# Two cross attention stages run as one sequence of 64 half tiles, with the value product turned round on four column tiles

### Which function is being tuned?

```python
x = x + _L0_attn_ref(_layernorm(x), ...)
x = x + _L0_xattn_ref(_layernorm(x), ctx_1024, mask, Wq, bq, Wk, bk, Wv, bv)   # stage "xa"
x = x + _L0_ffn_ref(_layernorm(x), ...)
x = x + _L1_attn_ref(_layernorm(x), ...)
x = x + _L1_xattn_ref(_layernorm(x), ctx_1024, ctx_1024, Wq, Wk, Wv, Wo)       # stage "xb"
x = x + _L1_ffn_ref(_layernorm(x), ...)

# both: 16 heads of 32, 77 context rows
q, k, v = heads(x @ Wq.T), heads(ctx @ Wk.T), heads(ctx @ Wv.T)
scores = einsum('bhqd,bhkd->bhqk', q, k) / sqrt(32)
# xa: scores += (1 - mask) * -10000;   xb: scores = where(k <= q, scores, -inf)
probs = softmax(scores, axis=-1)
out = einsum('bhqk,bhkd->bhqd', probs, v)       # xb: then out @ Wo.T
```

### Which lines change?

The loop over chunks is written out as one sequence of 64 half tiles with the same lags everywhere: turning the probabilities 2 steps behind the scores, the value product 3 steps behind, and from step 6 on an output tile every second step. Three x chunks are held where there were two. The value product has v (and then a block of 32 ones) as the stationary operand and the turned probabilities as the moving one; it writes values and denominators, both as features by rows, in four column groups of 32 of TensorE. VectorE takes the reciprocal of the 128 x 256 denominators and multiplies. For "xb" this is what the output projection wants, so L963 and L875 go; for "xa" the tile is turned back by four transposes, and VectorE adds x (before, GpSimd did). In "xb" the mask is added only in the first tile of each batch, and VectorE subtracts the maximum straight from PSUM, where GpSimd did it. x and the identity are loaded first, and v is computed in banks 6 and 7.

```diff
@@ -631,195 +631,293 @@
 
     HB = H // 2
     U = 2 * TJ
-    LT, LV = 2, 3
-    LF = 3 if wo is None else 2
-    q_steps = [LF + TJ + (m if wo is None else m // 2) for m in range(KD)]
-    STEPS = U + LV if wo is None else U + 7
+    G = NC * U
+    NT = NC * TJ
+    LT, LV, LO = 2, 3, 6
     W4 = 4 * SK
+    XR = 3
     scale = 1.0 / float(np.sqrt(HD))
     biased = bq is not None
+    gated = wo is not None
...
-        v1 = st.sb("v1", [SK, B, H, HD + 1])
+        v_s = st.sb("v", [SK, B, D])
+        ones = st.sb("ones", [SK, HD])
...
-        rec = st.sb("rec", [P, 2, HB])
+        rec = st.sb("rec", [P, 2, 2 * P])
         pT = st.sb("pT", [SK, 2, HB, P])
-        o = st.sb("o", [P, 2, TJ, D])
+        oT = st.sb("oT", [P, 2, KD, P])
...
+        part = lambda c, t: c * TJ + t + 1
+        masked = lambda g: not gated or (g // U) % CB == 0 and (g % U) // 2 == 0
+        adds = lambda g: sum(1 for i in range(g + 1) if masked(i))
+        turn_step = lambda c, t: (c - 1) * U + 1 + t
+        q_step = lambda c, m: (c - 1) * U + 5 + m // 2 * 2
...
+            for c in range(NC):
+                if not gated and c + 2 < NC:
+                    sp.wait_ge(add_done, (c + 1) * U)
+                    st.plain(sp)
+                    load_mask(c + 2)
+                sp.wait_ge(y_done, part(c, TJ - 1))
                 st.plain(sp)
-                sp.dma_start(mask[:, p], chunk_rows(mask_d, c)).then_inc(mask_in[p], 16)
-
-            def main(c, p):
-                sp.wait_ge(*y_done(c))
-                st.plain(sp)
-                sp.dma_start(chunk_rows(x_out, c), y[:, p]).then_inc(stored.sem, 16)
-
-            over_chunks(sp, NC, front, main)
-            sp.wait_ge(*stored(NC - 1))
+                sp.dma_start(chunk_rows(x_out, c), y[:, c % 2]).then_inc(stored[c % 2], 16)
+                if c + 3 < NC:
+                    load_x(c + 3)
...
+            def score(g):
+                c, u = g // U, g % U
+                dve.wait_ge(s_mm, g + 1)
+                if g >= 4:
+                    dve.wait_ge(p_mm, g - 3)
+                s3 = s_sb[:, g % 4]
+                raw = ps[:, 0:2, 0:W4].rearrange("p m (h s) -> p m h s", h=4)
+                s4 = s3.rearrange("p (m h) s -> p m h s", m=2)
+                if masked(g):
+                    if not gated:
+                        dve.wait_ge(mask_set, c + 1)
+                    elif g == 0:
+                        dve.wait_ge(mask_in[0], 16)
+                    row = mask[:, c % 2 if not gated else 0, u // 2]
+                    dve.tensor_tensor(s4, raw, row.unsqueeze(1).unsqueeze(1).to_broadcast([P, 2, 4, SK]), ALU.add).then_inc(add_done, 1)
+                    dve.wait_ge(add_done, adds(g))
+                if g >= 2:
+                    dve.wait_ge(sub_done, g - 1)
+                if masked(g):
+                    dve.tensor_reduce(mx[:, g % 2], s3, AX.X, ALU.max).then_inc(max_done, 1)
+                else:
+                    dve.tensor_reduce(mx[:, g % 2].rearrange("p (m h) -> p m h", m=2), raw, AX.X, ALU.max).then_inc(max_done, 1)
+                if gated:
+                    dve.wait_ge(max_done, g + 1)
+                    top = mx[:, g % 2].rearrange("p (m h) -> p m h", m=2).unsqueeze(3).to_broadcast([P, 2, 4, SK])
+                    dve.tensor_tensor(s4, s4 if masked(g) else raw, top, ALU.subtract).then_inc(sub_done, 1)
+
+            def evict(v):
+                T, half = v // 2, v % 2
+                dve.wait_ge(pv_mm, v + 1)
+                if v >= 2:
+                    dve.wait_ge(o_done, v - 1)
+                dve.reciprocal(rec[:, half], ps[:, 4, 2 * P:]).then_inc(rec_done, 1)
+                dve.wait_ge(rec_done, v + 1)
+                if half == 0 and T >= 2:
+                    dve.wait_ge(o_mm, T - 1)
+                dve.tensor_tensor(oT[:, T % 2, 2 * half:2 * half + 2, :].rearrange("p k t -> p (k t)"), ps[:, 4, 0:2 * P], rec[:, half],
+                                  ALU.mult).then_inc(o_done, 1)
...
+            for g in range(G + LO + 2):
+                c, u = g // U, g % U
+                if g > LO and (g - 1 - LO) % 2 == 0 and (g - 1 - LO) // 2 < NT:
+                    add_rows((g - 1 - LO) // 2)
+                if g < G:
+                    score(g)
+                    if u < TJ and c + 1 < NC:
+                        normalise(c + 1, u)
+                if 0 <= g - LV < G:
+                    evict(g - LV)
+                if g < G and u == U - 1:
+                    if c + 1 < NC:
+                        ready_mask(c + 1)
+                    if c + 2 < NC:
+                        stats(c + 2)
...
+            def score(g):
+                c, u = g // U, g % U
+                j, half = u // 2, u % 2
+                pe.wait_ge(q_done, part(c, 2 * half + 1))
+                if g:
+                    if gated:
+                        pe.wait_ge(sub_done, g)
+                    else:
+                        pe.wait_ge(add_done, g)
+                for mm in range(2):
+                    m = 2 * half + mm
+                    i = pe.matmul(ps[:, mm, 0:W4], qT[:, c % 2, m, j * P:(j + 1) * P], kblk[:, c // CB, m, :], start=True, stop=True)
+                i.then_inc(s_mm, 1)
...
+            def read(v):
+                b, half = v // (U * CB), v % 2
+                pe.wait_ge(pT_done, v + 1)
+                if v:
+                    pe.wait_ge(o_done, v)
+                for part_of in range(2):
+                    for k in range(2):
+                        at = (2 * part_of + k) * P
+                        for h in range(4):
+                            head = half * HB + 4 * k + h
+                            w = ones[:, :] if part_of else v_s[:, b, head * HD:(head + 1) * HD]
+                            i = pe.matmul(ps[h * HD:(h + 1) * HD, 4, at:at + P], w, pT[:, v % 2, 4 * k + h, :], start=True, stop=True)
+                i.then_inc(pv_mm, 1)
+
+            def put(T):
+                pe.wait_ge(o_done, 2 * T + 2)
+                if gated:
+                    n = wide_at["out", T]
+                    if n >= 2:
+                        pe.wait_ge(*freed(wide, n - 2))
+                    for k in range(KD):
+                        i = pe.matmul(ps[:, 6 + n % 2, :], oT[:, T % 2, k, :], wo_s[:, k, :], start=k == 0, stop=k == KD - 1)
+                else:
+                    n = side_at["out", T]
+                    pe.wait_ge(*freed(side, n - 1))
+                    for k in range(KD):
+                        i = pe.transpose(ps[:, 5, k * P:(k + 1) * P], oT[:, T % 2, k, :], ident[:, :])
+                i.then_inc(o_mm, 1)
...
-                    v = u - LV
-                    if 0 <= v < U:
-                        pe.wait_ge(*pT_done(c, v + 1))
-                        pe.wait_ge(*o_done(c, v))
-                        for h in range(HB):
-                            i = pe.matmul(ps[:, 4, h * (HD + 1):(h + 1) * (HD + 1)], pT[:, v % 2, h, :],
-                                          pick(v1, b)[:, (v % 2) * HB + h, :], start=True, stop=True)
-                        i.then_inc(pv_mm.sem, 1)
...
+            for g in range(G + LO + 1):
+                if g < G:
+                    score(g)
+                if 0 <= g - LT < G:
+                    turn_p(g - LT)
+                for c in range(1, NC):
+                    for t in range(TJ):
+                        if turn_step(c, t) == g:
+                            turn(c, t)
+                if 0 <= g - LV < G:
+                    read(g - LV)
+                for c in range(1, NC):
                     for m in range(KD):
-                        if more and u == q_steps[m]:
-                            project_q(c + 1, 1 - p, m)
-                    if wo is not None and u >= 8 and u % 2 == 0 and (u - 8) // 2 < TJ:
-                        j = (u - 8) // 2
-                        pe.wait_ge(*oT_done(c, j + 1))
-                        if j >= 2:
-                            pe.wait_ge(*y_done(c, j - 1))
-                        elif more:
-                            pe.wait_ge(*q_done(c + 1))
-                        for k in range(KD):
-                            i = pe.matmul(ps[:, 6 + j % 2, :], oT[:, j % 2, k, :], wo_s[:, k, :], start=k == 0, stop=k == KD - 1)
-                        i.then_inc(wo_mm.sem, 1)
-                    if wo is not None and u >= 6 and u % 2 == 0 and (u - 6) // 2 < TJ:
-                        j = (u - 6) // 2
-                        pe.wait_ge(*o_done(c, 2 * j + 2))
-                        if j:
-                            pe.wait_ge(*oT_done(c, j))
-                        elif more:
-                            pe.wait_ge(*f.xT_done(c + 1))
-                        for k in range(KD):
-                            i = pe.transpose(ps[:, 5, k * P:(k + 1) * P], o[:, p, j, k * P:(k + 1) * P], ident[:, :])
-                        i.then_inc(oT_mm.sem, 1)
-
-            over_whole(pe, NC, first, main)
+                        if q_step(c, m) == g:
```

(247 more changed lines are left out.)

161 lines of the change are left out of this document (35 added, 126 removed).

### What did one profiled run look like?

How to read it: one execution, slowest core, us unless ns; L and a number is a source line. 1 busy time by engine, 2 the same in 40 slices (tenths; PEclk the granted TensorE clock), 3 DMA queues, 4 the chain that set the end, 5 groups by cost and what they waited for, 6 DMA issues and landing times. The chain is left out here.

```text
span 6051.2 us, 75900 instructions
## 1 busy us (share of the span) xinstructions
PE 5511.8 (91%) x25424; PEld 2859.8 (47%) x25424; DVE 2560.9 (42%) x4175; ACT 1684.1 (28%) x2196; POOL 1241.9 (21%) x888
## 2 busy tenths in 40 slices
PE   9999979979999899799977888748999999999999
PEld 4444456644445444444434555533444444444444
DVE  3252334344443232455522333364555555455554
ACT  1010023322211100333312222113434444444443
POOL 1010023311112000000021111142333333333333
PEclk9999989989999899999988889759999999999999
DMA  1010011131012222889861000229878764854546
GB/s 52 16 41 7 17 61 45 37 93 37 16 28 70 89 104 83 211 196 216 179 232 68 30 30 30 82 77 339 282 257 278 247 229 148 281 180 155 175 155 229
DMA packets 440922, 771.64 MB, mean 128 GB/s; under 512 B 68082, under 2 KB 210934, under 8 KB 440260
## 3 DMA queue, kind: packets, MB, share of 16 engines
q1 hardware_dynamic: 379588, 725.35, 36.4%
q0 software_dynamic: 34304, 44.13, 3.8%
q10 hardware_dynamic: 26880, 0.19, 0.3%
HBM read 577.27 MB, written 116.79 MB: 115 GB/s over the span
## 5 line engine op out<-in xcount | busy, mean ns | idle before, releaser
L2527 PE MATMUL ex_ps<-ex_w,ex_xT 128*64 128x512 f32 x5376 | 1228.2, 599 | 15.9 <-DVE ex_w L2411 15.8
L2411 DVE COPY ex_w<-ex_shelf 128x4096 f32 x336 | 770.4, 2293 | 518.6 <-PE ex_ps L2527 378.3
L2462 ACT ACTIVATE ex_w<-ex_shelf 128x4096 f32 x168 | 607.8, 3618 | 1044.9 <-PE ex_ps L2543 1010.2
L2527 PEld LDWEIGHTS ex_ps<-ex_w,ex_xT 128*64 128x64 f32 x5376 | 373.6, 137 | 652.6 <-issue 610.1
L2543 PE MATMUL ex_ps<-ex_w,ex_hT 128*64 128x256 f32 x5376 | 610.5, 380 | 5.5 <-ACT ex_hT L2478 3.8
L2381 POOL DMA_INDIRECT out<-ex_y,ex_ix_out x168 | 288.2, 1716 | 1176.2 <-DVE ex_ix L2399 800.2
L2543 PEld LDWEIGHTS ex_ps<-ex_w,ex_hT 128*64 128x64 f32 x5376 | 389.4, 137 | 270.4 <-issue 99.9
L2364 POOL DMA_INDIRECT ex_x<-moe_xn,ex_ix x168 | 410.2, 2442 | 96.6 <-issue 50.4
L1288 PE MATMUL ff_ps<-ff_w,ff_hT 128*128 128x512 f32 x768 | 347.7, 596 | 0.8 <-DVE ff_w L1170 0.8
L1445 PE MATMUL pr_ps<-pr_w,pr_xT 128*128 128x512 f32 x768 | 337.5, 597 | 5.1 <-DMA pr_bias<-L_attn_bq 5.1
L1243 ACT ACTIVATE ff_gT<-ff_ps,ff_bet,ff_gam 128x128 f32<-128x128 f32 x384 | 144.3, 460 | 457.4 <-PE ff_ps L1296 457.3
(11 more groups left out here) (269 smaller groups left out, 7365.8 us busy)
## 6 DMA issues: line engine op xcount, KB each, us to landing
ex_shelf<-L_ffn_w SPq DMA_DIRECT2D x128, 2048.0 KB
ex_shelf<-L_ffn_wo SPq DMA_DIRECT2D x64, 2048.0 KB
cv_gt<-cv_g SPq DMA_DIRECT2D x320, 128.0 KB, 3.4
cv_vt<-cv_v SPq DMA_DIRECT2D x256, 128.0 KB, 4.2
ff_x<-x SPq DMA_DIRECT2D x16, 1024.0 KB
at_low<-x SPq DMA_DIRECT2D x8, 1024.0 KB
x<-at_acc SPq DMA_DIRECT2D x8, 1024.0 KB, 4.2
xa_x<-x SPq DMA_DIRECT2D x8, 1024.0 KB
```

What stands on the lines that cost most here:

```text
L2411: dve.tensor_copy(w_s[n][:, :], pick(shelf[n], buf)).then_inc(w_set[n].sem, 1)
L2462: act.activation(w_s[2][:, :], pick(shelf[2], buf), ACT.Copy).then_inc(w_set[2].sem, 1)
L2527: mm = pe.matmul(ps[q * G:(q + 1) * G, which, 0:FQ], xT[:, p % 2, k, :], wu[which][:, k, q * FQ:(q + 1) * FQ], start=k == 0, stop=k == KD - 1)
```

### How long did it take before?

| what | value |
|---|---|
| the kernel's time, median | 6044.27 us |
| the profiled execution: its own time / its span | 6053.26 / 6051.2 us |
| busy over the span: PE, DVE, ACT, POOL | 91%, 42%, 28%, 21% |
| stage xa, window 900 to 950 us: PE, DVE, ACT, POOL busy | 46.17, 21.56, 17.45, 16.18 us of 50; clock 0.97 |
| stage xb, window 3740 to 3760 us: PE busy | 10.24 us of 20; clock 0.74 |
| PE at the full clock in a run of half tiles: scores (L921) / turning probabilities (L928) / value product (L939) | 1.28 / 1.04 / 1.87 us |
| PE turning 128 rows of x (L208) / one quarter of the q projection or one tile's output projection (L904, L953) | 0.60 / 3.68 us |
| DVE, mean: mask add (L782) / maximum (L788) / reciprocal of 8 (L799) / multiply 256 (L803) | 800 / 795 / 208 / 424 ns |
| DVE, mean: y out of PSUM (L811, only xb) / normalise a tile (L192) / statistics of a tile (L165) | 692 / 540 / 679 ns |
| ACT, mean: exp (L863) / probabilities to SBUF (L858) | 717 / 1018 ns |
| POOL: subtract (L736) | 1.22 to 1.48 us each |
| a 128-column matmul of 512 elsewhere (L1445) | x768, 337.5 us busy |

### Faster or slower?

The edit saved 4.0% of the run time.

The kernel takes 5801.15 us (median of 4 runs, 5797.62 to 5807.77) beside 6042.18 us before on the same chips: ratio 0.9602, 95% interval 0.9586 to 0.9619, so 241 us or 4.0% faster. The profiled execution has a span of 5802.2 us, 249 less than that of before. All but 4 us of it lie in the two changed stages.

| us | xa | xb |
|---|---|---|
| before: head / first to last score / tail / stage | 56.8 / 393.4 / 20.2 / 470.3 | 59.8 / 570.8 / 38.0 / 668.6 |
| after: head / first to last score / tail / stage | 48.5 / 332.8 / 25.8 / 407.1 | 48.7 / 408.0 / 29.7 / 486.3 |
| gained | 63.2 | 182.2 |

The account below looks back on a forecast made before the run. The prediction took TensorE to bound both stages, with VectorE longer in steps without projection after the change. It summed 6044 - 5 (xa's head) - 120 (xb: 115 in chunks, 5 at the head) = 5920 us, range 5835 to 5985.

Parts of the forecast that it names:

- TensorE bounds both stages: Both stages: TensorE is the limit; an xa chunk takes 51 us, an xb chunk 78 with drains and load waits.
- The value product: Each half tile: 32 instructions of 128 columns in four column groups cost 0.9 to 1.7 us, taken as 1.4, against 1.87.
- the strongest way to end slower: Value product: column groups don't overlap for pairs of passes, 3.4 us instead of 1.7, 128 times; 6120 us; slower at 0.06.
- The reciprocal: VectorE, each half tile: 6 ns an element, so 256 elements take about 1.8 us instead of 0.2.
- a cheap one: Both stages: a cheap reciprocal would instead give about 5860 us.
- The failed step: Steps without projection: VectorE's 4.4 to 5.4 us exceeds PE's 3.8, and the single output bank keeps both in lock step.
- the bare steps of xb: xb's chunk: two bare steps at 5.4 us each, in a chunk of near 60 us against 78.
- That xa would gain nothing in its loop: xa's chunk: six steps at 4.9 us and two projection steps at 10.4, 50 us, so only some 5 at the head.
- The heads: Start of each stage: some 5 us gained in xa and 5 in xb.

### Why was the prediction wrong?

The forecast was 5920 us, in a range from 5835 to 5985, with 120 us gained in xb and 5 in xa; measured were 5801 us, 182 and 63.

The main cause of the gain is that the constant lags and the early loads keep TensorE, which bounds both stages, at work: its idle time between first and last score fell from 125 to 24 us, and its clock rose from 0.97 and 0.91 to 1.00. With all of the change but the value product the kernel took 5885.6 us, 162 of the 241 us, 19 of these at the stages' heads (from a stage's first load to its first score). The second cause is the value product on four column groups, whose PE time fell from 247 to 165 us. On top of the rest it gave the other 81 us, all of them in xb; up to 15 of them may come from where the run with the old product turns its output.

Point by point:

- TensorE bounds both stages, and xb loses to drains and to a late x: right. With the new product, putting the drains back (the pipeline empties after every chunk) cost 85 us in xb, and the late load on top of them another 51.
- The value product was put between 0.9 and 1.7 us and taken as 1.4: it costs 1.0. The two-group rows of another stage (228 ns where the full width takes 440) pointed to the lower end for four groups. That there is a trap beside it was right too, but it lies in the order: with the products of one group in succession the cost was 2.39 us and the kernel took 5974 us. That is still faster than before; the strongest way to end slower had put 3.4 us on it. The time given for it was also added up wrong: 6044 and 220 less 120 is 6144 us, not 6120.
- The reciprocal was put at 1.8 us from 164 ns for 1 and 208 ns for 8 elements: it takes 1.75. This term was right. What it costs the kernel was not: the forecast put 60 us on it (5860 us with a cheap one), and with an ordinary operation of 424 ns in its place the kernel was 17 us faster, 28 by the two stages.
- The failed step: that VectorE's 4.4 to 5.4 us a half tile set the length of every step without projection, since one output bank keeps the engines in lock step. For xa it gave six steps of 4.9 us and two of 10.4, 50 us a chunk. Measured are 3.51, 4.25, 4.33, 4.50, 4.33, 9.99, 3.50 and 9.99 us, 44.4 in all. VectorE is saturated in the four middle steps only, and what it is behind is carried over into the next projection step, in which TensorE has 7 us of projection to do. For this output bank TensorE waited 7.6 us in all of xa and 3.4 in all of xb. So a step does not always last as long as its slowest engine; what counts is the sum over as many steps as the buffers let an engine fall behind. For the bare steps of xb the forecast was 5.4 us and the trace has 3.45; xb's chunk was put near 60 us and takes 54.2. With the reciprocal left out, the two loops became only 15 and 2 us shorter.
- That xa would gain nothing in its loop: wrong by 61 us, in two ways. The 51 us a chunk of before held idle time of TensorE, 38 us in all, and a slower clock, and the change takes both away. The forecast put VectorE's steps in their place, 50 us a chunk where 44.4 were measured, which is 46 us over 8 chunks. With the old product in the new sequence xa took 407.2 us, as long as with the new one (407.1). So the turned product does bring xa nothing: the 32 extra turns (21.6 us) and 15 us of new waits for VectorE take it back. That the sequence brings nothing was wrong.
- The heads were put 5 us shorter each: 8 and 11. In xb the tail is 8 us shorter, in xa 6 us longer, where the reciprocal stands in a chain with nothing to hide it; left out, it made that tail 8 us shorter.

In xb the terms close: 163 us of the loop (80 of idle time, 83 of TensorE's work with its clock), 11 of the head and 8 of the tail make 182.

The order of the two parts matters. In xa either of them alone brought most of the gain: with the drains and the new product the stage took 417.5 us, with the new sequence and the old product 407.2, before 470.3. The drained kernel of this comparison also kept the early loads and statistics, so how much of its 53 us is the product's is worked out, not measured alone: its loop has 33 us less of busy TensorE and 18 less of idle than that of the kernel before. In xb, with the drains and the late load put back under the new product, the stage took 622.6 us, 46 less than before: by this order the new product, the head (11 us) and what was done to mask and subtraction come to 46 us together, where by the other order the product alone came to 81. What mask and subtraction do by themselves stays open; no run took them apart.

The Trainium skill, "TensorE: Matmul & The Clock Gate", section "Part 3: Packing small matmuls — row/col tiling", says that matmuls whose outputs lie in different column groups run at the same time, and gives 2.38 times for three tiles. The traces here agree that they do, with four groups: one of each group in turn, 16 instructions start within 0.46 us, as long as four of one group take alone. That section's factor, of three tiles of 512 columns, is not what was measured here: group after group the same 32 instructions took 2.39 us instead of 1.01. The Trainium skill, "VectorE: DVE Perf Modes", section "First, the fixed hardware budget", says that the reciprocal is an iterative divide with a repeat count of 8. The trace agrees in kind: 6.2 ns an element (208 ns for 8, 1751 for 256) beside 1.04 for the subtraction and the multiply (800 ns for 616 elements and 424 for 256). That is a factor of six; the count itself no run here shows.

### What carries over to other kernels?

Where one engine bounds a loop and another comes close in some steps, don't add up the slower engine of each step: add each engine's work over the stretch that the buffers span, and charge the difference only there: over a whole chunk of xa, 44.4 us, TensorE was busy for 42.5 and VectorE for 36.1. When small products are put on column groups, issue one of each group in turn; the grouping alone without the order gave away 1.4 us of each 2.4. Before a chunked pipeline is tuned inside, count what it idles at each chunk's end and start and behind late loads: with the old value product kept, the two loops became 144 us shorter, of 241 in all.

### What did the hardware show that was not expected?

With the groups issued one after the other, the last four instructions of a group still ran beside the first four of the next, so that the 32 took 2.39 us.

With the drains put back, TensorE stood twice for 1.8 to 2.7 us at the start of a chunk of xb, with 1.3 us of scores between. In seven of the eight chunks the scores behind the second stand ran at half clock (2.39 us instead of 1.27), so that a short fill cost more than its waits. It is no rule: in the fourth chunk, after two stands of 1.82 us, they ran at the full clock, and so they did at the start of xb in the changed kernel, after stands of 2.65 and 2.21 us.
